# Four attention layers on two images a core: the second layer's probabilities in a ring of ten slots instead of eight

### What does this kernel compute?

```python
# layer 0: group norm, SiLU, one head of 128;    x = x + conv(softmax(q k^T) v)
# layer 1: squeeze-and-excite gain, four heads of 32, and a softmax whose rows are summed out the other way:
att = jax.nn.softmax(jnp.einsum('bhnd,bhdm->bhnm', q, k) * scale, axis=-1)
o = jnp.einsum('bhdn,bhnm->bhdm', v, att)
gate = sigmoid(conv(o)); x = o * gate + o
# layer 2: eight heads of 16;                    x = x + proj(softmax(q k^T) v)
# layer 3: group norm, eight heads of 16;        x = x + proj(softmax(q k^T) v)
```

### What does the change do?

In layer 1 the tiles go round a ring of ten slots. Slots 0 to 7 are those of `probs`; slots 8 and 9 lie in the first 2048 columns of the second image's part of `y_all`, which the second image's later mix fills. They held turned rows of the second image's layer 0 until its last mix, so their first use waits for that mix. All other layers keep eight slots. The tile that has to be released before a slot is written is now looked up in a table; for each layer-1 tile from the eleventh on it is the one ten tiles earlier, and for the first tiles of layer 2 the last user of their slot. `row_shift` still has eight columns.

```diff
 RING = 8
+WIDE_RING = RING + 2
...
+def ring_slot(n):
+
+    first, end = SLOTS * STEPS[0], SLOTS * (STEPS[0] + STEPS[1])
+    return (n - first) % WIDE_RING if first <= n < end else n % RING
+
+
+def ring_users():
+
+    last, free = {}, []
+    for n in range(SLOTS * sum(STEPS)):
+        free.append(last.get(ring_slot(n), SLOTS * STEPS[0] if ring_slot(n) >= RING else 0))
+        last[ring_slot(n)] = n + 1
+    return free
+
+
+SLOT_FREE = ring_users()
...
+        def ring(n):
+            slot = ring_slot(n)
+            return probs[:, slot, :] if slot < RING else y[SLOTS - 1][:, N * (slot - RING):N * (slot - RING + 1)]
...
                 for h in range(4):
                     cols = slice(32 * h, 32 * h + 32)
-                    ins = pe.matmul([mix_ps, side[0]][j][cols, :], v_scaled[:, c % 2, cols], probs[:, (first + h) % RING, HALVES[j]],
+                    ins = pe.matmul([mix_ps, side[0]][j][cols, :], v_scaled[:, c % 2, cols], ring(first + h)[:, HALVES[j]],
                                     start=c == 0, stop=c == CH - 1, tile_position=(0, 32 * h))
...
-                        act.activation(probs[:, n % RING, :], probs[:, n % RING, :], ACT.Exp, bias=row_shift[:, i % RING:i % RING + 1],
+                        act.activation(ring(n), ring(n), ACT.Exp, bias=row_shift[:, i % RING:i % RING + 1],
                                        scale=-1.0, accum_out=row_sum[:, i // 4 % 2, i % 4:i % 4 + 1]).then_inc(S["probs_ready"], 1)
                     else:
 
                         act.wait_ge(S["scores_ready"], t["scores_ready"].value(n + 1))
-                        act.wait_ge(S["probs_used"], t["probs_used"].value(n - RING + 1))
+                        act.wait_ge(S["probs_used"], t["probs_used"].value(SLOT_FREE[n]))
...
                             elif n >= RING:
-                                vec.wait_ge(S["probs_used"], t["probs_used"].value(n - RING + 1))
-                            vec.tensor_scalar(probs[:, n % RING, :], score_ps[0 if lone(turn, i) else n % 2][:, :], -SCALE[0] if layer == 0 else -1.0, None,
+                                vec.wait_ge(S["probs_used"], t["probs_used"].value(SLOT_FREE[n]))
+                            vec.tensor_scalar(ring(n), score_ps[0 if lone(turn, i) else n % 2][:, :], -SCALE[0] if layer == 0 else -1.0, None,
                                               ALU.mult, ALU.min, accum_out=row_shift[:, i % RING:i % RING + 1]).then_inc(S["rows_max_ready"], 1)
```

### What does the profiler show before the change?

One profiled execution on the slowest core, in us unless ns is written; L12 is line 12 of the kernel. 1 busy time (PEld: TensorE's weight loads), 2 busy tenths in 40 slices (PEclk: granted clock), 3 DMA queues, 4 the chain that ended last, 5 costly groups with the idle time before them and its releaser, 6 DMA issues.

```text
span 659.1 us, 15230 instructions; the slowest of 8 cores (650.6 to 659.1 us)
## 1 busy us (share of the span) xinstructions
PE 594.3 (90%) x6529; PEld 246.7 (37%) x6529; DVE 500.3 (76%) x915; ACT 424.8 (64%) x546; POOL 75.9 (12%) x82
## 2 busy tenths in 40 slices
PE   4879899897888778999999999999999999999996
PEld 3535455342232222443443334343334343343322
DVE  3463445666677896889999888999887999999561
ACT  2464456676794334787776768676758777677582
POOL 3000030012060000032000303100302300002000
PEclk9999999898996777999999999999999999999998
DMA  5000033006062000034000003500001700000000
GB/s 161 0 1 0 1 127 129 0 31 225 1 134 61 1 0 1 2 90 109 2 2 6 4 1 73 123 3 4 5 1 35 161 2 4 6 2 2 33 2 32
DMA packets 12551, 26.08 MB, mean 40 GB/s; under 512 B 2980, under 2 KB 3236, under 8 KB 12356
## 3 DMA queue, kind: packets, MB, share of 16 engines
q1 hardware_dynamic: 12196, 25.04, 14.2%
q10 hardware_dynamic: 288, 0.08, 0.1%
HBM read 2.65 MB, written 1.05 MB: 6 GB/s over the span
## 4 chain that ended last, share of the span: by engine, by line
PE 68%; DVE 14%; issue 7%; ACT 5%; POOL 2%; DMA 2%; ACTq 0%; DVEq 0%; POOLq 0%
PE side_ps L446 19%; PE score_ps L446 14%; PE mix_ps L728 14%; DVE row_max L1483 7%; PE side_ps L451 3%; PE score_ps L657 3%; PE mix_ps L696 3%; DVE probs L1618 2%; PE score_ps L653 2%; PE mix_ps L717 2%; ACT probs L1307 2%; ACT probs L1301 1%; PE side_ps L717 1%; DMA weights_sb<-weights 1%; PE side_ps L696 1%
## 5 line engine op out<-in xcount | busy, mean ns | idle before, releaser
L1483 DVE TENSOR_REDUCE row_max<-side_ps 128x1 f32<-128x512 f32 x489 | 306.9, 681 | 35.6 <-PE side_ps L446 32.3
L1307 ACT ACTIVATE probs<-score_ps 128x1024 f32<-128x1024 f32 x256 | 249.6, 1021 | 88.3 <-PE score_ps L446 87.9
L446 PE MATMUL side_ps<-k_wide,q_wide 96*32 96x512 bf16 x1956 | 196.5, 388 | 10.5 <-DVE row_max L1483 5.5
L446 PE MATMUL score_ps<-q_wide,k_wide 98*32 98x512 bf16 x2048 | 179.0, 379 | 3.1 <-ACT probs L1307 2.8
L1301 ACT ACTIVATE probs<-probs,row_shift 128x1024 f32<-128x1024 f32 x80 | 91.6, 1146 | 72.4 <-DVE probs L1618 72.1
L728 PE MATMUL mix_ps<-probs,v_pad 128*32 128x512 f32 x1024 | 132.6, 592 | 0.8 <-ACT probs L1307 0.8
L1618 DVE TENSOR_SCALAR_CACHE_REDUCE probs<-score_ps 128x1024 f32<-128x1024 f32 x80 | 96.7, 1219 | 38.6 <-PE side_ps L717 21.5
L446 PEld LDWEIGHTS side_ps<-k_wide,q_wide 96*32 96x32 bf16 x1956 | 53.9, 96 | 114.4 <-DVE row_max L1483 50.5
L446 PEld LDWEIGHTS score_ps<-q_wide,k_wide 98*32 98x32 bf16 x2048 | 57.1, 97 | 81.1 <-issue 34.1
L657 PE MATMUL score_ps<-k_wide,q_wide 128*128 128x512 f32 x128 | 58.5, 536 | 16.8 <-DVE probs L1618 16.7
L657 PEld LDWEIGHTS score_ps<-k_wide,q_wide 128*128 128x128 f32 x128 | 22.8, 210 | 55.4 <-DVE probs L1618 35.8
(11 more groups left out here) (164 smaller groups left out, 464.8 us busy)
## 6 DMA issues: line engine op xcount, KB each, us to landing
q_wide<-q_high SPq DMA_DIRECT2D x20, 256.0 KB
k_wide<-k_high SPq DMA_DIRECT2D x20, 256.0 KB
q_wide<-q_high SPq DMA_DIRECT2D x4, 512.0 KB
k_wide<-k_high SPq DMA_DIRECT2D x4, 512.0 KB
q_wide<-q SPq DMA_DIRECT2D x4, 512.0 KB
k_wide<-k SPq DMA_DIRECT2D x4, 512.0 KB
weights_sb<-weights SPq DMA_DIRECT2D x1, 1168.0 KB, 11.6
x_in<-x SPq DMA_DIRECT2D x2, 512.0 KB, 7.6
```

The source lines that it names most:

```text
L446: ins = pe.matmul(tile[rows, :], left[:, rows], right, start=start, stop=stop, tile_position=(0, 32 * strip))
L1307: act.activation(probs[:, n % RING, :], score_ps[n % 2][:, :], ACT.Exp, scale=SCALE[layer]).then_inc(S["probs_ready"], 1)
L1483: vec.tensor_reduce(row_max[s][:, i:i + 1], tile[:, :], AX.X, ALU.max).then_inc(S["max_taken"], 1)
```

### What were the times without the change?

| | us |
|---|---|
| time, median of 3 (lowest, highest) | 659.2 (658.77, 659.2) |
| profiled execution, its own time | 660.9 |
| span of the profiled core (all cores 650.6 to 659.1) | 659.1 |
| busy: TensorE matmul | 594.3 (90%) |
| busy: VectorE | 500.3 (76%) |
| busy: ScalarE | 424.8 (64%) |
| busy: GpSimd | 75.9 (12%) |

### What did the forecast say?

The prediction took VectorE as the loaded engine from 204 us and a mostly busy TensorE as the limit before. Gains of 3 and 2 us summed to 5 us, 659.2 to 654.2 us, range 650.5 to 658.4 us.

### Did it help?

Faster: a run takes 0.84% less time than it did.

The kernel with the change takes 654.55 us against 659.2 us; the ratio is 0.9916 (95% interval 0.9898 to 0.9934), so 4 to 7 us less. The profiled execution took 652.59 us; its cores span 646.2 to 650.8 us, 648.3 us as a mean, against 655.6 us before. Over the executions counted the mean of the eight cores' spans is 649.1 us (three executions, 648.3 to 650.4 us) against 655.1 us (21 executions, 654.4 to 655.8 us), 6.0 us less. This mean varies less than the slowest core does.

What follows compares the result with a forecast made beforehand.

Steps and rivals of the forecast that it cites:

- one of its terms: Layer 1 before 204 us: nine earlier ring waits, at most 7 us at 0.8 us each, taken as 2 us.
- the split of the sum: Second attention layer: 3 us from ring waits from 204 us on, plus 2 us from the earlier ones.
- next layer's first exponential: Start of the next layer: it now needs the last mix, but ScalarE copies that out first anyway; no cost.
- two tiles freed: Layer 1 ring: tiles 4c+8 and 4c+9 fall into slots whose readers ended with the mix before; 12 ring waits go.
- 3 us forecast: Layer 1 from 204 us: VectorE is the loaded engine; its 3 ring waits, 3.1 us, come off as 3 us.
- what is won just ahead of the row maxima: Just ahead of 204 us: gains meet the landing of the next layer's rows, for which TensorE already waits 2.1 us.
- the step that failed: Layer 1 before 204 us: nine ring waits at 0.8 us each give at most 7 us, 2 us taken.
- The discount to a third: Before 204 us: 2 us of at most 7 us, as other tiles' waits on VectorE and the rows' landing take over.
- an undersized term: Layer 1 before 204 us: 2 us taken for the nine earlier ring waits, of at most 7 us.
- the sum of 5 us: Whole kernel: 3 us from 204 us on plus 2 us before, 659.2 us to 654.2 us.
- The side that was feared: VectorE's waits merely shift, next layer's maxima collide with mixes, TensorE idles, its clock falls further: 660.5 us; slower: 0.05.

### Why the forecast of 654.2 us was right, and one of its terms was not

**The outcome.** The kernel got faster: 659.2 to 654.55 us, and 0.84% by the ratio of 0.9916 (interval 0.9898 to 0.9934). The cause is that VectorE no longer waits for a slot until TensorE has ended the second half of a mix. With the new addresses but the old releases the kernel took 659.6 us, ratio 1.0001 to the kernel before. The forecast was 5 us less, in a range of 650.5 to 658.4 us. It named this cause, and direction and sum came out; the split of the sum did not. Layer 1 is read here in three stretches: the first from its first mix to ScalarE's copy of the first image's mix, the middle one from there to TensorE's first matmul for the row maxima of layer 2, the last one from there to the last mix. The granted clock is a share of 2.4 GHz. That the next layer's first exponential, which now needs the last mix, would cost nothing held: behind that mix seven cores took 400.2 to 400.4 us before, and five took 400.2 to 400.6 us with the change.

**What the order of TensorE does to the ring.** The forecast said that the scores of the next tile stand ahead of the mix, so that with eight slots that tile's copy must wait for the mix. This held: VectorE's 12 waits for the second half of a mix, 21.5 us, are gone. It follows that only one tile in four is held up. The second tile of a chunk gets its scores after the mix that releases its slot. With nine slots the kernel took 653.62 us, ratio 0.9899, and no ring wait was left. The forecast spoke of two tiles freed; the second did not need it. The Trainium skill, "TensorE: Matmul & The Clock Gate", section "Step-by-step: what each phase is for", says that matmuls stay in program order and only weight loads are pulled ahead. The trace agrees as to the matmuls: before, a mix began at 227.84 us and the next scores behind it in program order at 230.35 us.

**The last stretch, 3 us forecast: 3.5 us measured there, and partly lost again later.** The forecast took all 3 us of VectorE's ring waits from 204 us on off the time. From TensorE's first matmul for the row maxima to the last mix of layer 1, VectorE is the loaded engine: before, it was busy 46.95 of 54.00 us on one core, so a wait of it should count in full. The stretch went from 53.2 to 49.7 us (means of the cores); with the old releases for the second image alone it took 53.1 us. At about the same granted clock, 0.80 before and 0.79 with the change, cores took 51.2 and 48.8 to 48.9 us, so some 2.4 us is the waits and the rest the clock. In the time only part of it is left: the kernel that releases only the first image's tiles earlier took 655.37 us, and by the mean of the cores' spans it has 650.5 us, between 655.1 us before and 649.1 us with the change. The first image so brought about 4.6 of the 6.0 us and the second about 1.4 us. Part of the rest went behind the last mix, as the end of this section tells.

**The middle stretch, forecast as partly lost, measured as lost.** The forecast said that what is won just ahead of the row maxima meets the landing of the next layer's rows. From the copy of the first image's mix to the first row maximum it is 31.5 us on each kernel. Three ring waits of together 4.3 us (on six cores; 6.6 and 5.8 us on the others) went there for nothing, since TensorE ends the stretch waiting for the rows that GpSimd splits and DMA moves. The timeline of one core before, and of one with the change:

```profile
194.90 0.55 SPq L901 DMA_DIRECT2D k_wide<-k_low  x1
...
201.51 0.61 PE L446 MATMUL side_ps<-k_wide,q_wide 96*32 96x512 bf16 x8 [2.15 <-DMA k_wide<-k_low]
```

```profile
189.74 0.55 SPq L926 DMA_DIRECT2D k_wide<-k_low  x1
...
196.34 1.04 PE L471 MATMUL side_ps<-k_wide,q_wide 96*32 96x512 bf16 x8 [2.75 <-DMA k_wide<-k_low]
```

From issue to use it is 6.6 us both times; on this core, with a granted clock of 1.00 in the stretch both times, 0.6 us more goes into waiting for the DMA. On six others the clock fell to 0.95 there with the change, and they wait only 1.2 to 1.4 us for the DMA; their stretch is 31.5 or 31.6 us all the same. With the ring waits of this stretch alone put back, it stayed at 31.5 us and the kernel took 654.68 us.

**The first stretch, the step that failed.** For all the ring waits ahead of the row maxima, nine of them, 0.8 us each was taken as the most, 7 us, and a third of it, 2 us, as likely. Three of the nine gave nothing, and the six of the first stretch gave 4.4 us (52.6 to 48.2 us). The discount to a third had no row behind it. At an equal granted clock the six gave about 2.6 us, not far from the 2 us; the rest of the 4.4 us is the clock, for which the term had nothing. Two effects were missed, the second the larger.

The first is what stands behind a wait. The first ring wait of the first image holds up, in VectorE's order, the sum of the second image's layer 0 and its pooled mean, for which TensorE then stands. One core before and the same one with the change:

```profile
120.30 1.23 DVE L1618 TENSOR_SCALAR_CACHE_REDUCE probs<-score_ps 128x1024 f32<-128x1024 f32 x1 [3.26 <-PE side_ps L717]
...
122.24 0.21 DVE L1555 TENSOR_SCALAR pooled<-xsum 128x1 f32<-128x1 f32 x1
...
122.51 0.22 PE L586 MATMUL side_ps<-pooled,weights_sb 128*32 128x1 f32 x2 [1.71 <-DVE pooled L1555]
```

```profile
119.15 1.22 DVE L1643 TENSOR_SCALAR_CACHE_REDUCE y_all<-score_ps 128x1024 f32<-128x1024 f32 x1 [2.24 <-PE side_ps L721]
...
121.35 0.22 PE L611 MATMUL side_ps<-pooled,weights_sb 128*32 128x1 f32 x2 [0.67 <-DVE pooled L1580]
```

That is 1.0 us of TensorE. With this one wait put back the first stretch took 50.1 us instead of 48.2 us; with the wait put back and the pooled mean set ahead of it 48.4 us. At an equal clock of 0.93 these are 49.4 to 49.6, 48.3 to 48.8 and 48.4 to 48.8 us, so this one wait is about 0.9 us, and the rest of its 1.9 us is clock.

The second is the granted clock. TensorE on this core in four windows of 4 us, first before, then with the change (window, length, busy, PEclk):

```profile
120.00:124.00 4.00, 2.04 (x11) 0.94 0.00 0
124.00:128.00 4.00, 4.00 (x13) 0.50 0.00 0
128.00:132.00 4.00, 3.21 (x13) 0.71 0.00 0
132.00:136.00 4.00, 4.00 (x17) 1.00 0.01 2
```

```profile
120.00:124.00 4.00, 3.07 (x17) 1.00 0.00 0
124.00:128.00 4.00, 4.00 (x24) 1.00 0.00 0
128.00:132.00 4.00, 4.00 (x18) 1.00 0.03 6
132.00:136.00 4.00, 3.69 (x19) 1.00 0.00 0
```

PEclk is the granted clock. Before, TensorE was idle for about half of the first window and then ran at 0.50, the 1.2 GHz level. With the change it was idle for about a quarter and stayed at 1.00, the 2.4 GHz level. This pair shows the difference at its largest, for the idle time does not decide it alone. Another core of the change, with the same 3.07 us busy, fell all the same:

```profile
122.00:126.00 4.00, 3.07 (x18) 1.00 0.00 0
126.00:130.00 4.00, 4.00 (x19) 0.57 0.00 0
```

And before, one core with the same 2.04 us busy of 4.00 us stayed at 1.00 behind it. By the granted clock, five cores before had about 7 us at the low level behind this wait, one half as much and two nothing; with the change four had half as much and four nothing; with this one ring wait put back five had about 7 us and three nothing. Over the whole first stretch the clock was 0.90 on six cores before (52.7 to 53.4 us) and 0.93 on two (51.1 and 51.2 us); with the change it was 0.93 on six (48.3 to 48.8 us) and 0.96 on two (47.0 and 47.2 us). So at an equal clock the waits gave about 2.6 us, and the remaining 1.8 of the 4.4 us came as clock. The clock's part differs between executions: with ten slots and the old releases six cores had 0.93 here, and the stretch took 51.6 us as a mean, not 52.6 us. By the Trainium skill, "TensorE: Matmul & The Clock Gate", section "What's actually happening", the array runs at 1.2 GHz unless activity releases its throttle, and at 2.4 GHz then; the windows above agree with the two levels, 0.50 and 1.00, and in them the low one stands behind idle time; which idle time a fall follows differs from core to core.

**Why the terms are larger than the time.** The three stretches give 7.8 us as a mean of the cores in one execution, but the timed kernel gained only about 5.5 us by its ratio, and the mean of the cores' spans over the executions fell by 6.0 us. The time is that of the slowest core. With the change that core, in the profiled execution, ran most of its last 12 us at the low clock and took 403.5 us behind the last mix, where five others took 400.2 to 400.6 us (two more 400.8 and 401.7 us):

```profile
637.30:643.30 6.00, 4.93 (x30) 0.72 0.05 19
643.30:649.30 6.00, 3.41 (x30) 0.50 0.02 9
```

Which core this meets differs from run to run, but it comes with the earlier releases of the second image's late tiles. Of the 40 cores in one execution each of the five kernels that have them, 14 took 403.1 to 403.6 us behind the last mix; of the 24 cores of the three kernels that do not (the one before, ten slots with the old releases, and the first image alone) none took over 401.9 us. By what way the releases lead to it was not tested. It costs a core that it meets some 3 us; as means of the cores the five kernels took 401.0 to 402.4 us behind the last mix and the three 400.4 to 400.7 us. The forecast had no term for it. So the sum of 5 us met the time partly because an undersized term and a loss that was not forecast offset each other. The side that was feared, 660.5 us by a clock that falls further, did not come: in the first stretch the clock rose. Its fall near the end is of the feared kind, but smaller than the gain.

### What carries over to other kernels?

When a ring holds up an engine, look in the program order of the engine that frees the slots for what stands ahead of the release: that gives how many slots are needed. Here one more was enough, and the depth beyond it was worth nothing. Price a released wait by stretch: nothing where a chain of splits and transfers lands last, nearly in full, within its stretch, where the waiting engine is the loaded one, and more than for its neighbours where other engines need what is queued behind it (here 1.9 of the 4.4 us of six waits). Ahead of that, count the idle time of TensorE about the wait, as a fall of its clock can follow it. Then check the stages behind the change too: a gain in one stretch can be lost at the end of the kernel, by a clock that falls there on some cores.

### What did the runs show of the hardware?

The time of a stretch with the same instructions comes in steps by how much of it ran at the low clock: with one ring wait put back, six cores took 49.4 to 49.6 us at 0.93 and two took 52.0 us at 0.87, in one execution. With the change the last stretch took 48.8 or 48.9 us on four cores at 0.79, and 50.4 to 51.0 us on the four at 0.73 or 0.76. The same idle time is followed by a fall of the clock on one core and not on another: before, two cores were busy for 2.04 us of the 4.00 us about the wait for the pooled mean, and in the next 4 us one had 0.50 and the other 1.00. Kernels that differ by one wait are therefore best compared stretch by stretch, on cores with an equal granted clock.
